# A two-block attention and FFN kernel: SP's stores of the query parts, each behind its own signal

**Profiler page.** The page is one execution under the profiler, slowest core; times in us unless marked ns, Lnnn a source line. Parts: engine busy times, 40 slices in busy tenths (PEclk is TensorE's granted clock), DMA queues, the critical chain, the costliest instruction groups (busy, mean ns, idle before and its releaser), DMA issues.

```text
span 1217.9 us, 30870 instructions
## 1 busy us (share of the span) xinstructions
PE 1071.4 (88%) x9234; PEld 773.2 (63%) x9234; DVE 874.2 (72%) x2366; ACT 528.6 (43%) x953; POOL 511.1 (42%) x879
## 2 busy tenths in 40 slices
PE   7779999999999798989898669999999999766665
PEld 5557887777887566666664346666766667444443
DVE  4555666566565467677768669999999999479887
ACT  3312232222232211111113336666666666668886
POOL 1225444444444222221222034555555555556665
PEclk8779999999999899999999979999999999979999
DMA  8623233332223100000003686777777776630000
GB/s 228 160 64 87 81 86 94 95 94 83 83 87 94 38 1 1 0 0 0 1 1 82 135 172 163 165 162 161 166 166 162 162 165 138 217 110 26 26 26 31
DMA packets 121106, 116.08 MB, mean 95 GB/s; under 512 B 44867, under 2 KB 114022, under 8 KB 121062
## 3 DMA queue, kind: packets, MB, share of 16 engines
q1 hardware_dynamic: 119430, 115.20, 38.2%
q10 hardware_dynamic: 1632, 0.34, 0.1%
HBM read 79.15 MB, written 36.00 MB: 95 GB/s over the span
## 4 chain that ended last, share of the span: by engine, by line
PE 58%; DVE 19%; issue 8%; ACT 5%; SPq 4%; POOL 2%; DMA 1%; DVEq 1%; POOLq 0%; ACTq 0%
PE bank L1565 27%; PE bank L1722 6%; DVE nm L1330 6%; PE bank L1850 5%; PE bank L1836 4%; PE bank L1805 4%; PE bank L1659 3%; DVE hT L1262 2%; PE bank L1648 2%; DVE yn L1249 2%; PE bank L1928 2%; ACT v_all L1049 1%; POOL rs L731 1%; DVE v_all L1450 1%; PE bank L1720 1%
## 5 line engine op out<-in xcount | busy, mean ns | idle before, releaser
L1330 DVE TENSOR_REDUCE nm<-bank 112x1 f32<-112x375 f32 x512 | 252.8, 539 | 32.7 <-PE bank L1805 31.9
L985 ACT ACTIVATE pT<-bank 125x448 f32<-125x448 f32 x384 | 184.9, 543 | 86.4 <-PE bank L1836 85.3
L1805 PE MATMUL bank<-ks,qs 96*128 96x375 bf16 x512 | 163.1, 332 | 9.8 <-DVE nm L1330 8.5
L1836 PE MATMUL bank<-qs,ks 128*128 128x112 bf16 x1536 | 137.7, 214 | 5.2 <-DMA qs<-mrow 4.9
L1836 PEld LDWEIGHTS bank<-qs,ks 128*128 128x128 bf16 x1536 | 111.7, 99 | 28.8 <-DMA qs<-mrow 4.8
L1722 PE MATMUL bank<-wffT,hT 128*112 128x256 f32 x384 | 101.6, 399 | 0.0
L1850 PE MATMUL bank<-pT,vaug 125*32 125x112 f32 x3072 | 100.7, 264 | 0.6 <-ACT pT L985 0.5
L936 ACT ACTIVATE yT<-bank,bcol,gcol 128x448 f32<-128x448 f32 x48 | 32.1, 720 | 152.3 <-PE bank L1707 152.3
L1565 PE MATMUL bank<-wv1T,ctxT 128*125 128x256 f32 x384 | 88.0, 379 | 0.0
L1565 PE MATMUL bank<-ctxT,wk1T 128*128 128x375 f32 x256 | 86.4, 480 | 0.0
L917 ACT ACTIVATE pr<-bank,ebias 112x375 f32<-112x375 f32 x32 | 18.3, 573 | 156.1 <-DVE ebias L1178 156.1
(11 more groups left out here) (206 smaller groups left out, 2313.7 us busy)
## 6 DMA issues: line engine op xcount, KB each, us to landing
k_parts_dram<-kp SPq DMA_DIRECT2D x192, 93.8 KB, 3.4
ks<-k_parts_dram SPq DMA_DIRECT2D x64, 281.2 KB, 4.2
cnat<-in_ctx_dram SPq DMA_DIRECT2D x32, 375.0 KB
ks<-k_parts_dram SPq DMA_DIRECT2D x64, 187.5 KB, 4.1
ks<-k_parts_dram SPq DMA_DIRECT2D x64, 93.8 KB, 3.8
q_parts_dram<-qp SPq DMA_DIRECT2D x48, 112.0 KB, 2.3
qs<-q_parts_dram SPq DMA_DIRECT2D x64, 84.0 KB, 3.4
x_stream<-in_x_dram SPq DMA_DIRECT2D x4, 896.0 KB, 13.6
```

Source lines behind the costliest of these rows:

```text
L985: act.activation(pT[:, u % 6, :], B3[u % 3][0:TP], ACT.Exp).then_inc(probs_made, 1)
L1330: dve.tensor_reduce(nm[:, h:h + 1], scores[0:L], AX_X, ALU.max, negate=True).then_inc(head_max_taken, 1)
L1805: mm(A3[h % 2 if first else h % 3], qs[par][0:KS, h * L:h * L + P], ks[par][0:KS, h * T:(h + 1) * T], start=True, stop=True).then_inc(max_ ...
L1836: last = mm(B3[c][:, j * L:(j + 1) * L], ks[par][:, h * T + c * TP:h * T + c * TP + P], qs[par][:, h * L:(h + 1) * L], start=True, stop=True)
```

**Old kernel.**

- median of 3 runs: 1219.73 us (1214.78, 1219.73, 1220.14)
- the profiled execution: 1219.69 us, of which its span 1217.9 us
- busy share of the span: PE 88%, DVE 72%, ACT 43%, POOL 42%
- chain that ended last, by engine: PE 58%, DVE 19%, issue 8%, ACT 5%, SP's queue 4%, POOL 2%, DMA 1%
- stores of query parts: 48 of 112.0 KB, median 2.3 us from issue to landing
- query stage: from 653 us (first evicted part) to 703 us (last maximum)

**Computes.**

```python
x = x + xattn0(layernorm(x), ctx)        # one head
x = x + ffn0(layernorm(x))               # three blocks: linear, layernorm, gelu, linear, residual
x = x + xattn1(ctx, layernorm(x))        # 16 heads of 16; queries from x, keys and values from ctx
x = x + ffn1(layernorm(x))               # rmsnorm, int8 rounding, ternary weights, relu squared

def xattn1(ctx, latents):
    q = latents @ w_q.T                  # the queries, made for all 32 rows
    k, v = split(ctx @ w_kv.T)
    attn = softmax(einsum('blhd,bshd->bhls', heads(q), heads(k)) * 16 ** -0.5)
    return einsum('bhls,bshd->blhd', attn, heads(v)) @ w_out.T + b_out
```

**Change tried.**

`store_q` had one wait ahead of its six DMAs, for the third part. Now each part's two DMAs have a wait of their own: the first part for the first count of `q_parts12_made`, the second part for the second, the third part for `q_rest_part3_made` as before. The order of the DMAs stays as it was. Behind it, every line has a number higher by 4.

```diff
             def store_q(i, s):
-                sp.wait_ge(q_rest_part3_made, 4 * i + 2 * s + 2)
+
                 for part in range(3):
+                    if part < 2:
+                        sp.wait_ge(q_parts12_made, 4 * i + 2 * s + 1 + part)
+                    else:
+                        sp.wait_ge(q_rest_part3_made, 4 * i + 2 * s + 2)
                     for c in range(KC):
                         sp.dma_start(
```

**Effect.** Run time stayed within half a per cent, down by 0.36%.

The changed kernel takes 1214.51 us (median of 20 runs, 1212.81 to 1218.33), the kernel before 1217.97 us in the same comparison (20 runs, 1214.78 to 1223.96). The ratio is 0.9964 with a 95% interval of 0.9955 to 0.9974: 3.2 to 5.5 us faster.

What follows compares the result with a forecast made beforehand. Stores were taken to set the pace in three places of the query stage; first parts of groups 3, 5 and 7 start 1.9, 3.3 and 4.2 us sooner, cumulatively, so 1219.73 - 4.2 = 1215.5 us, range 1211.5 to 1219.5.

Steps and rivals of the forecast that it cites:

- What bounds the stage: Query stage: no single engine; landings of last stores hold up the first parts of groups 3, 5 and 7.
- if ScalarE still waits for stores: Sign that the forecast is wrong: ScalarE's 8.4 us of store waits ahead of first parts should go to nearly nothing.
- Step 1: Groups 0 and 1: group 0's last store, the query loads and group 1's last landing all come 2.30 us sooner.
- Step 2: Group 3: product 3 ends later than the store lands, so the first part starts 1.9 us sooner.
- Steps 3 to 6: Groups 5 to 7: products decide, first parts of 5 and 7 start 3.3 and 4.2 us sooner; stage ends at 699.0.
- The base of the sum: Starting profile of the kernel before, 1219.69 us: each landing taken at what it took there, 4.00 us for group 3's store.
- The two more waits: SP's two added waits per group in the query stage: counted as costing nothing, with 0.54 us as upper bound.
- Slow landings: Rival, query stage: all stores take 4.00 us to land, giving 1217.0 us; chance 0.17.
- The clock at the end: Rival, last ten maxima: TensorE's clock stays up, saving 0.6 us there and giving 1213.8 us; chance 0.13.
- The clock in the middle: Rival, query products 5, 6 and 7: TensorE's clock falls, each takes 1.7 us more, giving 1220.6 us; chance 0.04.

Runs made afterwards that it cites:

- e5: Kernel before, with a third buffer of query parts in place of hT and all parts still stored behind the third; ratio 0.9974 to the kernel before.
- e3: Changed kernel, with first and second part both stored behind the second part's signal; ratio 0.9975 to the kernel before.
- e4: Changed kernel, with keys and queries of batch 0's heads 8 to 15 loaded behind group 5's stores; ratio 0.9974 to the kernel before.
- e1: Changed kernel, with the split waits kept in groups 0 and 1 alone; ratio 0.9970 to the kernel before.
- e6: Changed kernel, with a third buffer of query parts in place of hT; ratio 0.9971 to the kernel before.
- e2: Changed kernel, with the split waits kept in the loop alone, groups 2 to 7; ratio 0.9993 to the kernel before.
- e7: Kernel before, without split waits, with keys and queries of batch 0's heads 8 to 15 loaded behind group 5's stores; ratio 1.0005 to it.

**Why the prediction was right, and where it missed.**

- **What bounds the stage: right.** Three landings set the pace, and with a third buffer (e5) they cost nothing and 4.0 us of the stage are gone. The sign "if ScalarE still waits for stores" did show, though, in group 3 (1.8 us): steps 1 and 2 failed.
- **Step 1, groups 0 and 1: the size was wrong.** "Group 0 can have all of that, since SP is through with its key loads at 654.08" took SP's issue for the transfer. The landing gained 1.38 us instead of 2.30, as the key loads' data stood ahead of the stores. The packets, e3 (an issue 1.2 us later lands 0.25 us later) and e4 (half the key data, query loads 2.30 us behind the last issue instead of 3.37) show it.
- **Step 2: wrong in consequence.** "That is now later than the store" did not hold: the store of group 1 landed 0.6 us behind product 3, and group 3 gained 1.3 us instead of 1.9.
- **Steps 3 to 6: right, less that difference.** Groups 5 and 7 gained 2.7 and 3.5 us instead of 3.3 and 4.2; each time a product had taken the store's place, and the end of the stage moved by as much as group 7's first part. Where the cause of step 1 is taken away (e4), the first parts of groups 3, 5 and 7 start 0.07, 0.14 and 0.21 us later than forecast, 0.07 us for each product that one of them follows.
- **The base of the sum: partly luck.** The forecast counts from a profile in which the landing of group 3's store took 4.00 us. Group 5's step from 1.9 to 3.3 us, 1.4 of the 4.2, hangs on that (see e1). With a usual landing in the kernel before, the same steps would have given less, and the forecast does not count that case.
- **The two more waits** were counted as nothing, rightly as far as the issue times show: with the change the last stores of groups 3 and 5 are issued 5.00 and 5.01 us behind their first parts (674.10 and 684.15 us), where it was 7.33 us both times, so 2.33 and 2.32 us sooner for the 2.3 of the forecast.
- **Slow landings:** this rival had the right symptom in another place. The landing that held things up was group 0's, for the data ahead of it. Group 1's last store landed in 2.5 us, and a landing of 4.2 us did occur, on group 4's last store, where it cost nothing. By the rule of the Trainium skill ("DMA: Bandwidth & Descriptors", "Latency and other measured facts") a loaded HBM makes a landing late; the runs show a nearer cause, data ahead on the same queue. The Trainium skill, on the same page, section "Queues, rings and completion order", says that on each DMA engine descriptors are consumed in ring order; the trace agrees, with the stores' packets beginning at 655 where the key data ends.
- **The clock at the end:** the granted clock was 0.50 there as before, after an idle time of 3.36 us instead of 4.63, so this rival did not come about. In e4, where the gaps ahead were 2.30 and 1.26 us, it was 0.50 too. By the Trainium skill's "TensorE: Matmul & The Clock Gate" ("HAM oscillation — how this bites in real kernels") gaps bring the clock down; the trace agrees, with 0.50 behind an idle time of 3.36 us.
- **The clock in the middle** stayed at 1.00; products 5, 6 and 7 took 3.17 us each, as before. So not every gap brings it down: in the kernel before it was 1.00 there too, with one gap of 3.09 us.

**What to carry to other kernels.**

A store that is issued earlier lands earlier by less, here 1.38 us for 2.34, while data of earlier transfers is still ahead of it on the queue: read the DMA engines' busy slices, not the time at which the issuing engine was through. Splitting one signal into several pays just up to the next thing that is late, here a product that had ended 1.0 to 1.9 us ahead of the landing, so work out that second term first; parts of such a change don't add. A late landing in the one profile that a forecast starts from is part of its gain: look whether it comes again in other profiles. Before a signal is split, look for a dead tile that can be one more buffer: it took the same waits away without it.

**What the runs showed of the hardware that I had not expected.**

The stretches outside the edited stage differ by more than the change is worth: over the nine profiles the first first part starts between 649.19 and 653.15 us, and from the last maximum to the end it takes 513.6 to 516.4 us. A stage's own length, read between two of its instructions, is steadier: 46.09, 46.10 and 46.11 us in the three kernels in which no first part waits for a store (e4, e5, e6). So it can show half a microsecond (46.58 and 46.09 us) where the intervals of the times, some 2 to 5 us wide, do not.

Where a landing counts, it is only as steady as the queue ahead. The query loads behind group 0's stores start at 10.43 or 10.44 us in all four kernels that store group 0 behind its third part with no key data left ahead (before, e2, e5, e7), and at 8.88, 9.06 and 9.38 us in the three that issue its last store at 5.68 or 5.69 us behind all six key loads (e6, the change, e1).
